# Where VectorE loads a slot's three packed words in the edge sum of a graph layer

**Trace summary.** One profiled execution on the slowest core, in us unless ns is written; L12 is line 12 of the kernel. 1 busy time (PEld: TensorE's weight loads), 2 busy tenths in 40 slices (PEclk: granted clock), 3 DMA queues, 4 the chain that ended last, 5 costly groups with the idle time before them and its releaser, 6 DMA issues.

```text
span 8764.9 us, 139892 instructions
## 1 busy us (share of the span) xinstructions
PE 5477.0 (62%) x45326; PEld 4376.6 (50%) x45327; DVE 2623.9 (30%) x6033; ACT 1597.9 (18%) x3464; POOL 3312.1 (38%) x3295
## 2 busy tenths in 40 slices
PE   4444444246776666895343435443343999999998
PEld 3322222133333334893232324333233999999998
DVE  4100000157776665214222223222224111111111
ACT  1111111002345662012111112111110000000000
POOL 2354545455555550003666662666663000000000
PEclk7555555567777777997666667666665999999999
DMA  6111111252223333443222224222223666666665
GB/s 242 37 45 40 42 41 41 49 62 68 75 80 81 89 88 77 141 156 123 64 62 69 62 70 118 62 69 61 67 64 76 200 198 198 198 199 199 198 198 165
DMA packets 531584, 914.64 MB, mean 104 GB/s; under 512 B 223563, under 2 KB 365916, under 8 KB 530348
## 3 DMA queue, kind: packets, MB, share of 16 engines
q1 hardware_dynamic: 285816, 621.27, 22.9%
q0 software_dynamic: 104896, 162.89, 9.0%
q10 hardware_dynamic: 140646, 128.06, 4.8%
HBM read 705.38 MB, written 205.67 MB: 104 GB/s over the span
## 4 chain that ended last, share of the span: by engine, by line
PE 49%; another core or an unknown queue 21%; issue 15%; DVE 8%; DVEq 3%; ACT 3%; DMA 1%; ACTq 1%; POOL 0%; SPq 0%; POOLq 0%
PE bank L1390 27%; PE bank L1255 5%; PE bank L1244 3%; PE bank L1335 2%; PE bank L1092 2%; DVE edge_sums L1859 2%; PE bank L1416 1%; PE bank L1367 1%; DVE onehot L1774 1%; DVEq L518 1%; PE bank L1154 1%; PE bank L1157 1%; PE bank L1408 1%; PE bank L1142 1%
## 5 line engine op out<-in xcount | busy, mean ns | idle before, releaser
L742 POOL DMA_INDIRECT rows<-relation_table,staged_rows x1664 | 1679.3, 1009 | 1690.7 <-DMA staged_rows<-table_rows_of_tiles 1200.3
L1390 PE MATMUL bank<-own_term,h_transposed 128*128 128x192 f16 x16464 | 1378.2, 247 | 55.4 <-DMA h_transposed<-edge_counts_T 32.9
L1390 PEld LDWEIGHTS bank<-own_term,h_transposed 128*128 128x128 fp8e4 x16464 | 1364.8, 98 | 56.7 <-issue 55.9
L742 POOL DMA_INDIRECT rows<-node_table,records_in x832 | 876.5, 1053 | 789.3 <-PE bank L1244 524.9
L727 POOL DMA_INDIRECT rec_dst<-staged_records,staged_record_rows x781 | 750.2, 961 | 904.5 <-ACT staged_record_rows L850 521.6
L1390 PE MATMUL bank<-own_term,staged_records 128*128 128x192 f16 x12348 | 1032.4, 246 | 0.0
L1390 PEld LDWEIGHTS bank<-own_term,staged_records 128*128 128x128 fp8e4 x12348 | 1020.0, 98 | 0.0
L1859 DVE TENSOR_TENSOR edge_sums<-edge_sums,bank 128x96 f32 x1664 | 421.3, 253 | 1743.6 <-remote 859.7
L1335 PE MATMUL bank<-rows,onehot 128*128 128x96 f32 x3328 | 565.1, 334 | 319.8 <-issue 139.1
L1014 ACT CAST staged_records<-bank 128x512 fp8e4<-128x512 f32 (+1 forms) x637 | 332.7, 566 | 2147.4 <-remote 1245.9
L1335 PEld LDWEIGHTS bank<-rows,onehot 128*128 128x128 f32 x3328 | 525.3, 245 | 374.1 <-issue 364.0
(11 more groups left out here) (329 smaller groups left out, 6220.3 us busy)
## 6 DMA issues: line engine op xcount, KB each, us to landing
h_transposed<-edge_counts SPq DMA_DIRECT2D x280, 784.0 KB, 4.2
staged_records<-edge_counts SPq DMA_DIRECT2D x210, 784.0 KB, 4.2
h_transposed<-edge_counts_T SPq DMA_DIRECT2D x56, 784.0 KB, 4.3
rec_dst<-records_in SPq DMA_DIRECT2D x80, 520.0 KB, 9.7
records_in<-rec_dst SPq DMA_DIRECT2D x104, 400.0 KB
edge_counts_T<-staged_records ACTq DMA_DIRECT2D x343, 112.0 KB
staged_records<-edge_counts_T ACTq DMA_DIRECT2D x49, 784.0 KB
edge_counts<-staged_records ACTq DMA_DIRECT2D x49, 784.0 KB
```

The costliest lines, as they stand in the source:

```text
L742: pool.indirect_dma_start(out=rows[:, g, j, 0:D], out_offset=None, in_=source, in_offset=at(ap=index(g, j), axis=0)).then_inc(gathered[g], 16)
L1390: last = nc.tensor.matmul(banks[j][:, 0:2 * D], slots[c][:, at:at + P], z[:, c * SB + i, :], start=(c == 0 and i == 0), stop=(c == SG - 1 ...
```

**Old kernel.**

| | us |
|---|---|
| median of 3 runs (lowest, highest) | 7520.76 (7519.0, 7529.95) |
| span of the profiled execution | 8764.9 |
| the stretch with 96 slots of messages and pairs, in that execution | 1518, from 1852 to 3370 |
| the last ten propagation steps, in that execution | 1864, from 6900 on |

**Computes.**

```python
def _L0_gnn_ref(x, edge_index, edge_attr, We, be, W1, b1, W2, b2, gamma, beta):
    src, dst = edge_index[0], edge_index[1]
    msg = jax.nn.relu(x[src] + edge_attr @ We + be)
    aggr = jax.ops.segment_sum(msg, dst, num_segments=x.shape[0])
    h = x + aggr
    h = jax.nn.relu(h @ W1 + b1) @ W2 + b2
    mean = jnp.mean(h, axis=0)
    var = jnp.mean(jnp.square(h - mean), axis=0)
    h = (h - mean) * jax.lax.rsqrt(var + BN_EPS) * gamma + beta
    return jax.nn.relu(h)
...
    h = jnp.maximum(_layernorm(x, axis=-1), 0.0)
    x = x + _L0_gnn_ref(h, edge_index, edge_attr_32, L0_gnn_We, ...)
    ...   # a GCN layer, two relational layers, ten propagation steps on the same edges
    return x
```

**Patch.** In the 96 slots with pairs the load of the three words moves up. `numbers_of(G)`, which is the head of the old `pair_onehots`, is called in `add_messages` right behind the message one-hot, ahead of the wait for the gathered rows, and its register values are handed on to `pair_onehots`. The eight slots of the first two rounds have no pairs and are as before; their `add_sums` loads its one word where it did. No instruction is added or taken away on any engine.

```diff
-            def add_messages(it, g):
+            def add_messages(it, g, paired=False):
                 dve.wait_ge(rec_arrived[g], it * 16 + 16)
                 make_onehot(g, it * SLOTS + g, rec_in[:, g, :, 2].bitcast(F32))
+                numbers = numbers_of(it * SLOTS + g) if paired else None
                 dve.wait_ge(gathered[g], it * (16 * GT) + 16 * GT)
...
                 V.tensor_scalar(m, m, 0.0, None, ALU.max).then_inc(msg_ready, 1)
+                return numbers
...
-            def pair_onehots(lo, G):
-                known = "the tables are bounded when they are made"
+            known = "the tables are bounded when they are made"
+
+            def numbers_of(G):
+
                 v = values_of(dve, dve_words, G * WORDS_T, WORDS_T, 0, (1 << 24) - 1)
                 first = nc.s_assert_within(v[0] & 1023, 0, T - 1, skip_runtime_bounds_check_because=known)
                 b = nc.s_assert_within(v[0] >> 10, 0, NB - GT, skip_runtime_bounds_check_because=known)
+                return v, first, b
+
+            def pair_onehots(lo, G, numbers):
+                v, first, b = numbers
...
-                        add_messages(it + (LAG + at_round), g)
-                        pair_onehots((it + at_round) * (SLOTS * PER_SLOT) + g * (PER_SLOT), G)
+                        numbers = add_messages(it + (LAG + at_round), g, paired=True)
+                        pair_onehots((it + at_round) * (SLOTS * PER_SLOT) + g * (PER_SLOT), G, numbers)
```

**Outcome.** Faster: a run takes 0.68% less time than it did.

The changed kernel took 7475.3 us (median of four runs, 7469.09 to 7480.16); the kernel before took 7524.66 beside it (7519.0 to 7529.95). The ratio is 0.9932, with a 95% interval from 0.9919 to 0.9944, so the change made the kernel faster by 0.7%: 49 us by the medians. The forecast was 7472, with 49 us of gain.

A forecast was written before the change was run, and what follows sets the result against it. VectorE was taken to bound the slots in plain runs. 52 slots by 0.77 us are 40, 24 by 0.385 are 9, 20 by nothing: 49 us off 7520.8, so 7472 us; range 7447 to 7512.

The forecast's parts named there:

- The rival that PE bounds the slot in plain runs too: In the 96 slots, an earlier VectorE mostly waits longer for PE; 24 us gained, 7497 us; chance 0.22.
- stretched steps: Sequencer register steps in the 96 slots, up to 1.382 us instead of 0.063, taken for an effect of the profiled execution.
- The gain per slot: Between ReLU and first pair: the 0.69 us gap goes and some 0.08 us of overlap comes, 0.77 us taken.
- clean slot: One of the last slots, 11.28 us long, taken as model of a plain run; to become 10.51 us.
- The cover: The message one-hot, 1.22 us, was to hide the moved load and its step, with 0.13 us to spare.
- slower rival: The load does not run beside the message one-hot: 0.13 to 0.33 us a slot lost, 7533 to 7553; chance 0.08.
- The price of the longest load: Behind the message one-hot, a load of 0.946 us would hold the sum up by 0.07 us; set at nothing.
- the step behind the load: Sequencer step between the moved load and the sum, put at some 0.15 us.
- No gain at all: The case that the moved load brings nothing over the whole kernel; chance 0.14.
- half the gain: In the 24 slots from 2592 to 2983, ACT just under VectorE: 0.385 us a slot counted, 9 us.
- the 20 slots behind: Slots from 2983 to 3311: ACT, 12.6 us a slot, above VectorE before and after, so nothing counted.
- the 169.7 of the sign: VectorE's time without a releaser in front of its pairs, forecast to fall by some 60 us from 169.7.

The follow-up runs named there:

- e0: The kernel before, run again unchanged for a second profile: 7531.95 us, ratio 1.0004 to the kernel before.
- e2: The changed kernel with the load made twice behind the message one-hot, the second copy used for the pairs: 7511.84 us, ratio 0.9978 to the kernel before.
- e1: The changed kernel with the load one place later, behind the sum and ahead of the ReLU: 7479.67 us, ratio 0.9937 to the kernel before.
- e4: The kernel before with six of ACT's seven limits per row loaded singly, each behind the ReLU of the cell ahead: 7501.72 us, ratio 0.9954.
- e5: The changed kernel with six of ACT's seven limits per row loaded singly behind the cell ahead: 7447.1 us, ratio 0.9885 to the kernel before.

**Why the prediction was right, point by point.**

**The bound.** Right: in a plain run VectorE bounds the first 48 slots, and the gap of 0.69 us in front of the first pair is on the path there. The rival that PE bounds the slot in plain runs too (7497) falls with e0: its profile has 18 slots with a wait for PE, for 42.5 us, where the earlier trace rows had 75 slots; and the clock, put at 0.5 throughout for it, was 0.88 and 0.89 in the three windows of e0. The estimate of what the disturbed execution had added was too large. The mean slot was said to be 4.5 us longer by stretched steps, 432 us over 96. From the first one-hot to the last e0 takes 1217.5 us and the execution of before some 1502 (1852 to 3354.37), so some 285 us, 3.0 a slot, were the disturbance. The rest is in plain runs as well, the heads of rounds above all. It did not enter the sum, since it is in both kernels.

**The gain per slot.** 0.69 to 0.77 us was forecast, 0.77 taken. In the clean slot it is 0.78. In the first 48 slots it is 0.83: 35.3 us of idle time in front of the first pair, and 0.08 of overlap per slot, 3.8 us, are 39.1 of the 39.7. The new clean slot was to take 10.51 and takes 10.50. The mean slot was to be 11.1 and is 553.0 over 48, 11.5: the slots in the middle of the stretch are longer than those at its end in both kernels, a term that the sum did without.

**The cover.** The sign was right, the working was not. The load was put 0.1 us behind the one-hot's start, with 0.13 us to spare and a slower rival that decides from 0.3 us on. In interior slots it starts 0.8 to 0.9 us ahead of the one-hot (medians 0.90, 0.85 and 0.78 for the three; 0.3 to 1.0 in single slots) and ends some 1.2 us before the one-hot does. The sum took the load as hidden and it is, but the reason given, a start behind the one-hot, is wrong; that this cost the forecast nothing is luck. The step that failed is the reading of the earlier trace rows. There the load sat 0.06 us behind a one-hot that had itself just been waited for (0.34 us for PE), and this was taken for a general offset. The same offset appears in after only at heads, where the sequencer is the late one. This head's load and one-hot are of after:

```profile
L518 DVEq TENSOR_LOAD <-place_of_target x1: 765/765/765, 2022.3 to 2022.3; - x1
...
2022.21 1.23 DVE L1774 TENSOR_TENSOR onehot<-places,records_in 128x1024 f32<-128x1024 f32 x1 [2.53 <-issue]
...
2025.11 0.51 DVE L1815 TENSOR_SCALAR staged_records<-column_numbers,table_rows_of_tiles,source_column 128x896 f16<-128x896 f16 x1 [0.21 <-issue]
```

There, too, 0.21 us of the old gap is left. The price of the longest load was set at nothing, and that is what it was: the sum follows the one-hot's start by 1.14 us (median) in after as in e0, at heads too, where the cover was as thin as forecast; outside slot 8, which waits for gathered rows in both, the latest is 1.23. The 0.15 us set for the step behind the load was an estimate without a row; at the heads of e2 from slot 12 to slot 52, where the load ends last, the sum starts 0.13 us behind that end. The slower rival (7533 to 7553) is out for one load. For two, e2 shows it at heads: 0.6 to 0.8 us in front of the sum in the first 48 slots.

**The load behind the ReLU.** The forecast had the sequencer stand at the ReLU until its wait was over. That was right: in e0 the load starts 0.1 us behind the ReLU's start in every slot. No gain at all, which had a chance of 0.14, is out with the 7475.3 against 7524.66. Where VectorE did not wait the sequencer went on: in e1 it was past the one-hot and the sum 0.5 us before the first of them started (2447.2 and 2447.73), and VectorE sat idle in front of neither.

**The other engines.** PE fits as forecast, and still waits 1.56 us for a one-hot in the clean slot, as in the earlier trace rows. In the 24 slots ACT was named rightly: 9 us with half the gain, measured 9.8, and the windows of e4 and e5 put the missing half down to ACT. The half itself was a guess between all and nothing, and that it came out so near is luck. For the 20 slots behind, nothing was forecast and minus 2.8 measured, but ACT is only part of the reason. With its row heads lighter these slots are over 20 us shorter and the moved load is still worth 0.1 us, so a second bound, behind PE or ACT, stood right behind the first, and the forecast did not have it. The last four slots were worth 2.4 us for 3. The sum was 40 plus 9, and 48.3 us were measured in the stretch.

**The signs in the profile.** A clean slot of 10.5 us, no gap in front of the first pair, longer waits at line 1795: all came. The time without a releaser in front of line 1815 fell by 57 us against e0, from 68.5 and not from the 169.7 of the sign. The load's place behind the one-hot was the sign that did not come.

**What to carry to other kernels.**

In this loop a load into registers was free where the sequencer ran ahead of its engine (it started 0.8 to 0.9 us ahead of the one-hot, and the sum came 1.135 us behind the one-hot's start with the load as without), and cost about its full length behind the ReLU, whose wait was still open (0.69 us of idle time for a load of 0.75). So place it ahead of that wait; of the two places tried both did the same. Then ask which engine is next. Here the same move was worth 0.8 us a slot where VectorE was the bound, half of it where ACT was just under, and nothing in the last 20 slots, with ACT's row heads or without them; and loads at the head of ACT's rows, 3.2 us of each row, were worth 34 us of their own (7535.45 to 7501.72). Count the sequencer's steps in a long loop, and look at the number of instruction packets: the edit that added one step cost 3.0 us a round in the third of the three loops here, with one more packet a round, and next to nothing in the first two (1.5 us over 48 slots).

**What the hardware showed that was not expected.**

- In the 72 interior slots of after the load started while two to four engine instructions that stand ahead of it in the program had not yet started (four in 45 slots, three in 20, two in 7), 0.90, 0.85 and 0.78 us (medians by place in the round) ahead of the last of them, the one-hot. At heads it started 0.12 us behind the one-hot's start.
- One empty step per slot brought 11 more packets of instructions (157 to 168, 1.29 to 1.38 MB, 8.2 KB each), one at each jump back of the third loop and none in the first two, and 3.0 us to each round of the second window, 26 us by the ratios. The head of slot 80 went from 2.07 us of idle time to 4.56 and another 1.82 in front of the sum.
- One execution under the profiler took 1.17 times as long as the runs of the same kernel (8764.9 to 7520.76), with single register steps of line 1807 of up to 1.382 us; the next profile of the same kernel had none there over 0.109.
